# Bias matmuls of the expert layer over 128 rows instead of 3

### What is the reference?

```python
h = jax.nn.relu(jnp.einsum('nc,ech->neh', xf, w1) + b1)      # c = 256, h = 512
expert_out = jnp.einsum('neh,ehc->nec', h, w2) + b2
out = jnp.einsum('ne,nec->nc', weights, expert_out)          # weights: 0 but for the best two
```

### What was edited?

The two bias tensors get 128 partitions. GpSimd clears them once, after the router's constants are built in the cross attention pass; the load of the biases waits for that and fills rows 0 to 2. The bias matmuls then read 128 rows of ones and 128 rows of biases, of which 125 are zero.

```diff
             router.build(pool, shared.filled_all)
+            experts.clear_biases()
             for n in range(weights.needed["v"], len(pieces)):
                 weights.rest_piece(pool, n)
...
-        self.b1_rows = self.low.tensor("b1_rows", [router.PARTS, NE, HID], BF16)
-        self.b2_rows = self.low.tensor("b2_rows", [router.PARTS, NE, D], BF16)
+        self.b1_rows = self.low.tensor("b1_rows", [P, NE, HID], BF16)
+        self.b2_rows = self.low.tensor("b2_rows", [P, NE, D], BF16)
+        self.rows_cleared = sems.enter_context(nc.semaphore("e_rows_cleared"))
...
+    def clear_biases(self):
+        for t in (self.b1_rows, self.b2_rows):
+            self.nc.gpsimd.memset(t[:].rearrange("p e n -> p (e n)").bitcast(F32), 0.0).then_inc(self.rows_cleared, 1)
+
     def load_biases(self, sp):
         router = self.router
+        sp.wait_ge(self.rows_cleared, 2)
         sp.wait_ge(router.bias_stored, 16 * 2 * router.PARTS)
         for to, src in ((self.b1_rows, router.bias_rows1), (self.b2_rows, router.bias_rows2)):
-            sp.dma_start(to[:].rearrange("r e n -> r (e n)"), src).then_inc(self.bias_loaded, 16)
+            sp.dma_start(to[0:router.PARTS].rearrange("r e n -> r (e n)"), src).then_inc(self.bias_loaded, 16)
...
-        b1_rows, b2_rows, ones_rows = weights.b1_rows, weights.b2_rows, router.ones[0:router.PARTS]
+        b1_rows, b2_rows, ones_rows = weights.b1_rows, weights.b2_rows, router.ones
```

### What did one profiled run look like?

How to read it: one execution, slowest core, us unless ns; L and a number is a source line. 1 busy time by engine, 2 the same in 40 slices (tenths; PEclk the granted TensorE clock), 3 DMA queues, 4 the chain that set the end, 5 groups by cost and what they waited for, 6 DMA issues and landing times.

```text
span 549.9 us, 8955 instructions; the slowest of 8 cores (541.5 to 549.9 us)
## 1 busy us (share of the span) xinstructions
PE 416.4 (76%) x2938; PEld 341.6 (62%) x2938; DVE 375.7 (68%) x873; ACT 250.2 (46%) x629; POOL 215.4 (39%) x315
## 2 busy tenths in 40 slices
PE   3228486694628999999899989997663899999910
PEld 3118385584618877987698769874642677777710
DVE  2995989899515676488938893888988545533335
ACT  7432424344234687348624852586821133333303
POOL 4541341415102455024523451346674555444212
PEclk9757879697766999999999999998876899999975
DMA  6526151522574200110011001199221221211042
GB/s 183 158 47 126 39 98 57 116 59 52 120 220 171 63 1 1 42 36 6 20 60 39 2 5 37 38 282 336 69 77 39 69 69 50 58 58 51 23 148 82
DMA packets 42616, 44.07 MB, mean 80 GB/s; under 512 B 4963, under 2 KB 37989, under 8 KB 42569
## 3 DMA queue, kind: packets, MB, share of 16 engines
q1 hardware_dynamic: 39596, 36.13, 24.3%
q0 software_dynamic: 2976, 7.38, 4.2%
HBM read 25.60 MB, written 11.47 MB: 67 GB/s over the span
## 4 chain that ended last, share of the span: by engine, by line
PE 45%; DVE 20%; ACT 4%; DMA 3%; issue 2%; POOL 1%; SPq 1%; DVEq 0%; ACTq 0%; POOLq 0%
PE c_ring L68 5%; PE c_ring L69 5%; PE c_ring L70 5%; PE c_score L1295 4%; PE c_ring L1330 3%; PE e_yps L68 3%; PE c_ring L1318 3%; PE e_hps L68 2%; PE e_yps L70 2%; PE e_yps L69 2%; DVE c_top L1576 2%; PE e_tps L2214 2%; PE e_hps L70 2%; DVE e_w_lo L2040 2%; PE e_hps L69 2%
## 5 line engine op out<-in xcount | busy, mean ns | idle before, releaser
L1212 POOL TENSOR_SCALAR c_E<-c_E,c_recip 128x256 f32<-128x256 f32 x128 | 58.9, 478 | 66.0 <-DVE c_recip L1582 66.0
L1490 ACT ACTIVATE c_E<-c_score,c_bias 128x256 f32<-128x256 f32 x128 | 59.0, 483 | 0.0
L2139 POOL DMA_INDIRECT expert_shares<-e_y_sb,e_xb x23 | 24.6, 1070 | 47.6 <-DVE e_y_sb L2338 46.3
L1318 PE MATMUL c_ring<-s_ident,c_E 128*128 128x128 f32 x256 | 36.8, 284 | 6.3 <-POOL c_E L1212 4.8
L1576 DVE TENSOR_REDUCE c_top<-c_score 128x4 f32<-128x1024 f32 x32 | 39.0, 1220 | 3.4 <-PE c_score L1295 3.1
L2330 DVE TENSOR_TENSOR e_hT_lo<-e_tps,e_hT_hi 128x512 fp32r<-128x512 f32 x23 | 15.9, 690 | 35.3 <-ACT e_hT_hi L2287 35.3
L1318 PEld LDWEIGHTS c_ring<-s_ident,c_E 128*128 128x128 f32 x256 | 28.6, 144 | 15.9 <-POOL c_E L1212 10.8
L1330 PE MATMUL c_ring<-c_PT,c_V 128*64 128x256 f32 x256 | 34.5, 396 | 0.4 <-DVE c_PT L1559 0.4
L2281 ACT ACTIVATE e_h_f<-e_hps 128x512 f32<-128x512 f32 x23 | 13.7, 597 | 40.2 <-PE e_hps L70 40.2
L515 PE MATMUL g_grp<-g_level_x,g_level_k_hi 128*128 128x256 f32 x128 | 26.3, 305 | 7.0 <-issue 5.9
L546 PE MATMUL g_grp<-g_ones_col,g_sq 128*128 128x1 f32 x32 | 7.4, 351 | 31.8 <-ACT g_sq L653 24.7
(11 more groups left out here) (319 smaller groups left out, 1513.7 us busy)
## 6 DMA issues: line engine op xcount, KB each, us to landing
e_w_raw<-in_L_ffn_w_dram SPq DMA_DIRECT2D x16, 512.0 KB, 10.4
g_level_x<-g_level_q SPq DMA_DIRECT2D x16, 192.0 KB, 3.9
dispatched_rows<-s_unfilled SPq DMA_DIRECT2D x1, 3036.0 KB, 15.8
g_base_x<-g_base_q SPq DMA_DIRECT2D x16, 128.0 KB, 2.6
g_level_x<-g_level_q SPq DMA_DIRECT2D x16, 128.0 KB, 3.5
c_wkv_raw<-in_L_xattn_w_kv_dram SPq DMA_DIRECT2D x4, 512.0 KB, 8.7
e_share<-expert_shares SPq DMA_DIRECT2D x8, 256.0 KB, 5.3
g_x_in<-in_x_dram SPq DMA_DIRECT2D x4, 256.0 KB, 3.3
```

Of the source, the lines that this page charges most:

```text
L1212: ins = nc.gpsimd.tensor_scalar(e, e, recip[:, p % 4, j, tt:tt + 1], 1.0, ALU.mult, ALU.mult)
L1318: mm = nc.tensor.transpose(to[:, m * P:m * P + P], E[:, p % 4, j, tt, st * P:st * P + P], ident[:])
L1490: ins = nc.scalar.activation(E[:, p % 4, j, tt, :], score[:, 2 * (p % 2) + j, tt, :], ACT.Exp, bias=bias[:, p % 4, j, tt:tt + 1], scale=SCALE,
L2139: nc.gpsimd.indirect_dma_start(shares, bass.IndirectOffsetOnAxis(xb[:, b % XB, D:D + 1].bitcast(I32), 0), y_sb[:, b % YB, :], None, bounds ...
```

### How fast was the old version?

| | |
|---|---|
| time, median of 3 | 550.09 us |
| profiled execution: its time, span of the slowest core (core 7) | 551.61 us, 549.9 us |
| spans of all cores | 541.5 to 549.9 us |
| TensorE busy, 440 to 460 us / 460 to 480 / 480 to 500 | 19.42 / 20.00 / 20.00 us |
| VectorE, ScalarE, GpSimd busy, 460 to 480 us | 10.33, 6.97, 10.76 us |
| granted TensorE clock, 440 to 520 us | 1.00 |
| chain of waits: L2214 of two blocks in a row starts at | 465.12 and 469.51 us |
| bias matmuls L2202 and L2225 | 23 each, first 403.9, last 522.1 us |
| GpSimd: wait for ScalarE (`c_w_hi`) before its first weight piece (L983) | 4.3 us |
| GpSimd: memset of 128x128 f32 (L1965) | 198 ns |

### Did it help?

Faster: a run takes 1.5% less time than it did.

The kernel takes 541.6 us (median of 4 runs, 541.27 to 543.51) against 549.99 us in the same comparison: a ratio of 0.9845, 95% interval 0.9803 to 0.9887. The profiled execution took 541.93 us, its slowest core (again core 7) 540.2 us; the cores lie between 526.7 and 540.2 us.

A forecast was written before the change was run, and what follows sets the result against it. The prediction took TensorE to bound the expert stage from about 440 to 520 us; 0.5 to 0.56 us a block over 18 blocks made 9 to 10 us, so 541 us, between 538.5 and 546.

The forecast's parts named there:

- The stage is bound by TensorE: Expert stage, about 440 to 520 us: TensorE busy all of 460 to 500 us, other engines about half or less.
- a block's gain: Expert stage: repaired run-ahead of weight loads at both bias matmuls saves 0.5 to 0.56 us a block on TensorE's path.
- the loss at the start of each bias matmul: Entry into each bias matmul, after transposes: estimated to lose 0.06 to 0.09 us, part of the idle 0.17 us.
- the loss behind: Bias matmul and the L68 behind it, against normal distances: 0.19 us lost at the output, about 0.2 at the hidden layer.
- the 18 blocks: Blocks in the stretch that TensorE bounds, where the gain was to come: 9 to 10 us in all.
- The two bias matmuls have prices of their own: Forecast for the hidden bias alone over 128 rows: 0.30 us hidden, 0.29 output; block about 4.10 us, kernel about 545.
- The blocks before 441 us give nearly nothing: Five blocks before the 18 wait for VectorE and DMA, so they were to give nearly nothing.
- The clearing is free: Two added GpSimd memsets, 2048 and 1024 words a partition: under 4 us, inside its 4.3 us wait for ScalarE.
- the 198 ns of a memset of 128 words: Basis for pricing the GpSimd clearing: 198 ns for 128 words, taken as mostly fixed, giving under 4 us.
- The rival: At the bias matmuls, bf16 beside four-byte operands makes the break, not row count; kernel stays 550 us; within 0.5%: 0.10.

### Why was the prediction right?

**The main cause.** The kernel went from 549.99 to 541.6 us because the bias matmuls no longer break the run-ahead of TensorE's weight loads. Before, the load of the 3-row tile did not run ahead: the load lane stood idle for 0.17 us, and the load began only with its own matmul. At the hidden layer the next 128-row load came late too (0.23 us idle). With 128 rows both idle times are gone, and a block of the expert stage takes 3.80 us in place of 4.40 on all eight cores. With the clearing kept and the matmuls put back to 3 rows the block is at 4.40 us again and the kernel at 0.998 of the kernel before (0.9932 to 1.0028). The cause is the change of the tile between neighbours, not the few rows: 32 rows gave 4.40 us a block and 549.65 us, 96 rows 3.80 us a block and 541.3 us (single runs, beside 553.25 and 551.84 us of the kernel before), and a 3-row matmul directly behind another started at the normal distance of 0.23 us.

The Trainium skill, "TensorEngine Tiling (Array Packing)", section Key Properties, says that a change of tiling mode drains the engine, and its section Available Configurations has tiles of 128, 64 and 32 rows. The traces agree, if 96 rows count as the tile of 128 rows: 3 and 32 rows among 128 cost the 0.17 us of idle load lane each time, 96 rows none. They show the late loads and their price, not the drain itself.

**The stage is bound by TensorE, and stays so: held.** It is busy 20.00 of 20.00 us between 460 and 480 us before and after. GpSimd, which gathers and scatters the rows, went from 10.76 to 11.62 us busy in that window and still had the rows there in time.

**The size: a little more a block than forecast, a little less in the kernel's time.** The prediction priced a block's gain at 0.5 to 0.56 us; it was 0.60. Its terms were right: the loss at the start of each bias matmul, estimated at 0.06 to 0.09 us, measured 0.09 at both places (0.31 to 0.22 us for the two transposes ahead, 0.53 to 0.44 for the four), and the loss behind, put at 0.19 and 0.2 us, measured 0.20 and 0.21. The sum was low: those terms make 0.51 to 0.57 us, and the measured ones lie at the upper end or just above. From the forecast of 9 to 10 us for the 18 blocks came 541 us; the median is 541.6, a gain of 8.4 us. In the profiled pair the slowest core gained 9.90 us over 17 blocks. But the stretch before them, behind the last wait for a gather, ran at a fallen clock and took 0.67 us longer than before the change, which was not foreseen. That the forecast came within 0.6 us is in part luck: the runs themselves spread over 2 us (541.27 to 543.51).

**The two bias matmuls have prices of their own: held.** With the hidden bias alone over 128 rows the block took 4.10 us, half of the 0.60 us won, and the kernel took 0.9899 of the kernel before (0.9828 to 0.997).

**The blocks before 441 us give nearly nothing: held on the slowest core.** Its chain of waits ran through VectorE and a gather of 2.88 us and came to 441.02 us in both executions. TensorE only came to that gather earlier and waited longer: it stood idle 1.84 us in place of 1.48, and on all eight cores 1.80 to 1.96 in place of 1.19 to 1.57. The spans of the other cores shrank by 4.0 to 17.6 us, so something else moved them by several us either way, and one pair of executions does not tell what those blocks gave there.

**The clearing is free: held.** The two memsets took 2.70 us, inside a wait for ScalarE of 4.3 us, of which 1.68 us are left. That the 198 ns of a memset of 128 words are mostly fixed was misread: at 2.70 us for 3072 words, 128 words take by my estimate 0.11 us, more than half of it.

**The rival fell.** The prediction's strongest way to no gain was that bf16 between four-byte operands breaks the run-ahead. The bias load is still bf16 after the change, starts 0.11 us before its own matmul, under the transposes ahead, and costs nothing: the bias matmul and the one behind it take 0.44 us at the hidden layer, where two normal distances are 2 x 0.23.

### What carries over to other kernels?

In a stretch that TensorE bounds, look in the weight-load lane for loads that begin only when their own matmul begins: a small matmul of few rows among full ones cost about 0.3 us here beyond the time of its columns, some 0.1 us each at its own start and at the starts of the two matmuls behind it. Its own busy time (median 385 ns before, 379 after, at the hidden layer) did not show it. Padding the contraction with zeros to 128 rows (96 did as well) took no more streaming time and won all of it back. Where the few rows must stay, put such matmuls side by side: a second 3-row matmul behind the first cost only the time of its columns, 0.23 us, since the price falls due at the change. Price it by starts of whole blocks, and only where TensorE is the limit: in the blocks before 441 us, which wait for VectorE and gathers, the slowest core won nothing. All this was measured at a granted clock of 1.00, for bf16 rows among four-byte ones; 64 rows were not tried.

### What did the runs show of the hardware?

The time of a weight load hardly depends on its rows: 0.09 us for 3 and for 32 rows of bf16, 0.10 for 96 and for 128. The Trainium skill, "TensorE: Matmul & The Clock Gate", section LDWEIGHTS, has it go by columns alone, and these traces agree to 0.01 us. In its section The mechanism the same page of the Trainium skill lets weight loads overlap running matmuls only where the row groups differ, and beside that names loads into a background weight buffer as pulled ahead. Here loads of 128 rows ran under matmuls of 128 rows throughout (L69's load at 450.44 us, under L68's matmul and 0.23 us ahead of its own), so the first statement does not hold here, and the second fits.

A stretch at a fallen clock lies on the slowest core after the change, by windows (columns as above):

```profile
437.00:441.00 4.00, 2.16 (x19) 1.95 (x18) 1.12 (x2) 0.89 (x2) 3.19 (x4) 1.00 0.30 82
441.00:444.00 3.00, 3.00 (x19) 2.99 (x17) 1.11 (x2) 0.98 (x2) 2.30 (x3) 0.57 0.33 113
444.00:448.00 4.00, 4.00 (x19) 3.23 (x18) 1.27 (x3) 1.26 (x3) 2.04 (x2) 0.90 0.21 67
```

The granted clock was 1.00 from 437 to 441 us, then 0.50 from 442 to 444 us, the lower of the two levels (1.2 GHz), with matmuls of 256 columns 0.21 us apart in place of 0.12, after TensorE had stood idle 1.84 us for a gather. On this core the kernel before idled 1.48 us at the same place, and its clock was 1.00 from 430 to 500 us. The length of the idle time does not explain the fall: after the change the other seven cores idled 1.80 to 1.96 us for the same gather, each at its own time, and of them only core 4 shows the clock fall behind it (0.50 from 434 to 436 us); in the kernel before core 4 shows the same fall after 1.52 us (0.50 from 433 to 436 us). So such a fall came before the change too. What sets it off was not tried. On the slowest core it fell once in this stretch; the gain comes in every block.
